# Last spline convolution: row groups of 64 edges, eight picked tiles per block, reordered work

## The edit

The last spline works in two row groups: each matmul of outer products has 64 edges on its rows and 32 x 4 columns, and there are two for a tile, in different rows of PE and different result banks. A spread is [128, 32 x 4], half as wide, and one instruction of DVE makes two tiles of it. The ring of result banks goes from three of one bank to two of two banks, and each bank holds four tiles; to make room, the picks have one result buffer, not two. PE picks 8 tiles (four pairs) of a block and POOL gathers 24. On PE the near shifts of the next block come at tile 12 of the outer products, the turn of the block before at tile 12 as well, and the picks of the third and fourth pair for the next block at tiles 8 and 20. On DVE the first half of the basis and the first spread come before the second half; what it keeps of the picks lies between the spreads. ACT stores the rows of the block before amid the copies.

```diff
@@ -1252,7 +1252,7 @@
         self.near, self.shared, self.gathers = near, shared, gathers
         self.C8, self.V = o.per_tile, o.vb
         self.G = P // fout if fin > 1 else 1
-        self.RG = 2 if shared is not None else 1
+        self.RG = 2 if fin > 1 else 1
         self.CR, self.KR = self.C8 // self.RG, P // self.RG
         self.M = self.G * fout
         self.K, self.J = (125, fin) if fin > 1 else (25, 5)
@@ -1261,6 +1261,8 @@
         self.XS = TB // self.XT
         self.HT = TB // 2
         self.PT = 2
+        self.ST = max(1, 256 // (fin * self.CR)) if fin > 1 else 1
         self.bufs = 3 if near is not None else 2
         self.BT = 512 // (fin * self.CR) if fin > 1 else 1
         self.copies = TB // self.BT * self.RG
@@ -1303,7 +1305,7 @@
         ps = lambda nm, shape: c.enter_context(self.nc.psum_tensor(f"{name}_{nm}", shape, F32))
         if self.fin > 1:
-            self.ps_outer = [[ps(f"ps_outer{k}{r}", [self.K, self.BT, self.fin, self.CR]) for r in range(self.RG)] for k in range(3)]
+            self.ps_outer = [[ps(f"ps_outer{k}{r}", [self.K, self.BT, self.fin, self.CR]) for r in range(self.RG)] for k in range(2)]
         else:
             self.bank = 512 // (self.J * self.C8)
             self.ps_outer = [ps(f"ps_outer{k}", [self.K, min(self.bank, TB - t), self.J, self.C8])
@@ -1353,7 +1355,7 @@
         dve.sem_inc(self.positions, 1)
         dve.sem_inc(self.spreads, 1)
-    def points(self, dve, ch, m, b, turn, first=False):
+    def points(self, dve, ch, m, b, turn, first=False, halves=range(2)):
         nc, far = self.nc, self.far[b]
@@ -1387,7 +1389,15 @@
                 ch.put(nc.vector.tensor_mul(self.pair[:, here, :].rearrange("p t (a b) -> p t a b", a=5),
                                             v[:, here, 0, :].unsqueeze(3).to_broadcast(b55), v[:, here, 1, :].unsqueeze(2).to_broadcast(b55)))
             ch.wait()
-        for k in range(2):
+        self.make_basis(dve, m, halves, first)
+        if self.fin == 1:
+            ch.step(nc.vector.tensor_scalar(far[:, :, 0], self.rec[b][:, :, 0], float(N), None, ALU.is_lt))
+            ch.step(nc.vector.tensor_mul(self.third[:], v[:, :, 2, :], far[:].to_broadcast([P, TB, 5])))
+    def make_basis(self, dve, m, halves, first=False):
+        nc, v = self.nc, self.up[:].rearrange("p (t d) k -> p t d k", d=3)
+        for k in halves:
             if k == 1 or not first:
                 dve.wait_ge(self.products, m * TB + (1 - (1 - k) * self.HT))
@@ -1405,29 +1415,25 @@
                 nc.vector.tensor_mul(self.basis[k][:].rearrange("p t (a b) -> p t a b", a=5),
                                      v[:, ts, 0, :].unsqueeze(3).to_broadcast([P, self.HT, 5, 5]),
                                      v[:, ts, 1, :].unsqueeze(2).to_broadcast([P, self.HT, 5, 5])).then_inc(self.bases, 1)
-        if self.fin == 1:
-            ch.step(nc.vector.tensor_scalar(far[:, :, 0], self.rec[b][:, :, 0], float(N), None, ALU.is_lt))
-            ch.step(nc.vector.tensor_mul(self.third[:], v[:, :, 2, :], far[:].to_broadcast([P, TB, 5])))
-    def spread(self, dve, m, b, steps, apart=None):
+    def spread(self, dve, m, b, steps, apart=None, ahead=False):
         nc = self.nc
         bx = [P, self.XT, self.J, self.CR]
         for s in steps:
-            if s >= 2:
+            if s >= 2 or ahead:
                 dve.wait_ge(self.products, m * TB + ((s - 1) * self.XT + 1))
             if self.fin == 1:
                 nc.vector.tensor_mul(self.spread_to[s % 2][:], self.third[:].unsqueeze(3).to_broadcast(bx),
                                      self.mask[:].unsqueeze(1).unsqueeze(1).to_broadcast(bx)).then_inc(self.spreads, 1)
                 continue
-            bt = [P, self.J, self.CR]
-            for t in range(self.XT):
-                last = nc.vector.tensor_mul(self.spread_to[s % 2][:, t, :, :],
-                                            self.far[b][:, s * self.XT + t, self.col:self.col + self.fin].unsqueeze(2).to_broadcast(bt),
-                                            self.mask[:].unsqueeze(1).to_broadcast(bt))
-                if apart is not None and t < self.XT - 1:
+            bt = [P, self.ST, self.J, self.CR]
+            for t in range(0, self.XT, self.ST):
+                here = self.far[b][:, s * self.XT + t:s * self.XT + t + self.ST, self.col:self.col + self.fin]
+                last = nc.vector.tensor_mul(self.spread_to[s % 2][:, t:t + self.ST, :, :], here.unsqueeze(3).to_broadcast(bt),
+                                            self.mask[:].unsqueeze(1).unsqueeze(1).to_broadcast(bt))
+                if apart is not None and t < self.XT - self.ST:
                     apart.step(last)
             last.then_inc(self.spreads, 1)
@@ -1458,7 +1464,7 @@
         self.nc.tensor.matmul(self.ps_shift[:].rearrange("p t d -> p (t d)"), self.o.mask_t[:],
                               self.shift[b][:].rearrange("c t d -> c (t d)"), start=True, stop=True).then_inc(self.shifts, 1)
-    def outer_products(self, pe, m, third=None):
+    def outer_products(self, pe, m, third=None, next_shifts=None, turn_of=None, late=None):
         ring = len(self.ps_outer)
         for t in range(TB):
             if t % self.HT == 0:
@@ -1472,6 +1478,14 @@
                 pe.wait_ge(self.outers, m + 1)
             if third is not None and t == 2 * self.BT:
                 pe.wait_ge(*third)
+            if next_shifts is not None and t == 12:
+                self.near_shifts(pe, m + 1, *next_shifts)
+            if turn_of is not None and t == self.HT - self.BT:
+                self.turn(pe, turn_of)
+            if late is not None and t in (8, 20):
+                late[0].pick(pe, m + 1, 2 + (t == 20))
             basis, rows = self.basis[t // self.HT], self.spread_to[(t // self.XT) % 2]
             for r in range(self.RG):
                 part = slice(r * self.KR, (r + 1) * self.KR)
@@ -1525,7 +1539,7 @@
         act.sem_inc(self.copied, 1)
         act.sem_inc(self.out, 16)
-    def copy_products(self, act, m, amid=None):
+    def copy_products(self, act, m, amid=None, store=None):
         act.wait_ge(self.made, m + 1)
         if self.fin == 1:
@@ -1536,6 +1550,9 @@
             last.then_inc(self.outers, 1)
             return
         for q in range(TB // self.BT):
+            if store is not None and q == self.HT // self.BT - 1:
+                self.store_rows(act, store)
             if amid is not None and q == 12:
                 amid()
             act.wait_ge(self.products, m * TB + (q * self.BT + self.BT + 1))
@@ -1564,7 +1581,7 @@
-    LOW, HIGH, PAIRS = 4, 7, 3
+    LOW, HIGH, PAIRS = 4, 7, 4
     TILES = 2 * PAIRS
     def __init__(self, nc, c, g, name, width, table):
@@ -1583,14 +1600,10 @@
         self.turned_hot = [sb(f"turned_hot{j}", [P, 2, L, P], BF16) for j in range(self.PAIRS)]
         self.kept = sb("kept", [P, 2, H, width])
         self.ps_turn = c.enter_context(nc.psum_tensor(f"{name}_ps_turn", [P, 2, L, P], BF16))
-        self.ps_pick = [c.enter_context(nc.psum_tensor(f"{name}_ps_pick{k}", [P, 2, H, width], F32)) for k in range(2)]
+        self.ps_pick = c.enter_context(nc.psum_tensor(f"{name}_ps_pick", [P, 2, H, width], F32))
         self.rows_in, self.rec_in, self.split = sem("rows_in"), sem("rec_in"), sem("split")
         self.hots, self.turned, self.copied, self.picked, self.kept_sem = (
             sem(n) for n in ("hots", "turned", "copied", "picked", "kept"))
-    def before(self, j):
-        return j - 2 if j >= 2 else max(k for k in range(self.PAIRS) if k % 2 == j) - self.PAIRS
     def load(self, sp):
         o = self.o
@@ -1637,7 +1650,7 @@
         nc, shape = self.nc, [P, 2, self.HIGH, self.width]
         own = self.own[:, bass.ds(m * self.TILES + 2 * j, 2), :].unsqueeze(3).to_broadcast(shape)
         dve.wait_ge(self.picked, m * self.PAIRS + (j + 1))
-        nc.vector.tensor_mul(self.kept[:], self.ps_pick[j % 2][:], own).then_inc(self.kept_sem, 1)
+        nc.vector.tensor_mul(self.kept[:], self.ps_pick[:], own).then_inc(self.kept_sem, 1)
         dve.wait_ge(self.kept_sem, m * self.PAIRS + (j + 1))
         at = TB - self.TILES + 2 * j
         ch.step(nc.vector.tensor_reduce(far[:, at:at + 2, :], self.kept[:].rearrange("p u a f -> p u f a"), AX.X, ALU.add))
@@ -1657,11 +1670,11 @@
     def pick(self, pe, m, j, first=False):
         pe.wait_ge(self.copied, m * self.PAIRS + (j + 1))
-        if not first or j >= 2:
-            pe.wait_ge(self.kept_sem, m * self.PAIRS + (self.before(j) + 1))
+        if not first or j >= 1:
+            pe.wait_ge(self.kept_sem, m * self.PAIRS + j)
         for u in range(2):
-            to = self.ps_pick[j % 2][:, u, :, :].rearrange("p a f -> p (a f)")
+            to = self.ps_pick[:, u, :, :].rearrange("p a f -> p (a f)")
             for k in range(self.LOW):
                 for part in range(3):
```

(57 more changed lines are left out.)

## The program it belongs to

```python
new_pseudo = jnp.clip(pseudo + t[col] - t[row], 0.0, 1.0)
basis2, idx2 = spline_basis(new_pseudo)         # degree 1, 5 knots in each of 3 dimensions, K = 125
# spline_conv(x, row, col, basis2, idx2, conv_w, conv_b), x: [3125, 32], W: [125, 32, 32]
z = jnp.einsum('ni,kio->nko', x, W).reshape(N * K, Fout)
gathered = z[col[:, None] * K + idx]
msg = jnp.einsum('es,eso->eo', basis, gathered)
out = jax.ops.segment_sum(msg, row, num_segments=N)
return out / jnp.maximum(deg, 1.0)[:, None] + b
```

## The kernel as it stood

| what | value |
|---|---|
| time, median of 3 runs | 6624.84 us (6624.74 to 6632.54) |
| the profiled execution's own time | 6615.53 us |
| its span | 6613.5 us |
| mean granted clock of PE | 0.915 |
| PE busy | 4896.7 us, 74% |
| DVE busy | 4448.0 us, 67% |
| POOL busy | 4293.9 us, 65% |
| ACT busy | 1869.0 us, 28% |

### Profiler output for the unedited kernel

The page is one execution under the profiler, slowest core; times in us unless marked ns, Lnnn a source line. Parts: engine busy times, 40 slices in busy tenths (PEclk is TensorE's granted clock), DMA queues, the critical chain, the costliest instruction groups (busy, mean ns, idle before and its releaser), DMA issues. The chain is left out here.

```text
span 6613.5 us, 105382 instructions
## 1 busy us (share of the span) xinstructions
PE 4896.7 (74%) x34619; PEld 3649.1 (55%) x34619; DVE 4448.0 (67%) x11452; ACT 1869.0 (28%) x3144; POOL 4293.9 (65%) x4319
## 2 busy tenths in 40 slices
PE   5444444575759988888883677999998588888885
PEld 4444444454647766666662444555554466666664
DVE  7555555457878877777761306777776678787775
ACT  1222211346874444444440000000000133333332
POOL 1777777317837777777745255777774677676673
PEclk9999999987889998889896788999999799999997
DMA  4222221114432222222217581111111211111110
GB/s 73 79 79 79 79 79 56 23 33 144 167 129 58 59 57 57 58 57 56 57 42 246 180 287 37 37 38 38 38 37 29 30 20 20 19 19 19 19 19 13
DMA packets 389401, 440.54 MB, mean 67 GB/s; under 512 B 245539, under 2 KB 313104, under 8 KB 388765
## 3 DMA queue, kind: packets, MB, share of 16 engines
q1 hardware_dynamic: 202041, 289.96, 13.9%
q0 software_dynamic: 130592, 126.27, 10.7%
q10 hardware_dynamic: 56528, 21.19, 1.5%
HBM read 355.32 MB, written 82.34 MB: 66 GB/s over the span
## 5 line engine op out<-in xcount | busy, mean ns | idle before, releaser
L886 POOL DMA_INDIRECT ar_far<-att_table,ar_rec x1184 | 1210.6, 1022 | 423.4 <-issue 352.8
L1713 POOL DMA_INDIRECT p_far<-table,p_rec x962 | 958.3, 996 | 464.4 <-issue 284.5
L2540 PE MATMUL g_l_ps_sum<-g_l_row,g_l_of 128*128 128x392 f32 x3224 | 1063.1, 493 | 19.4 <-DVE g_l_of L2491 19.4
L2462 POOL DMA_INDIRECT g_l_got<-table,g_l_index x806 | 811.6, 1007 | 245.6 <-issue 229.1
L550 POOL DMA_INDIRECT rec_r<-so_r_rec,so_r_place x806 | 789.4, 979 | 245.7 <-issue 245.4
L2540 PEld LDWEIGHTS g_l_ps_sum<-g_l_row,g_l_of 128*128 128x128 f32 x3224 | 613.3, 190 | 469.8 <-DVE g_l_of L2491 20.6
L1486 PE MATMUL at_bank<-p_spread,p_basis 64*125 64x256 f32 x4736 | 615.6, 404 | 108.1 <-ACT p_outer L1545 108.1
L505 PE MATMUL so_r_look<-so_r_table,so_r_lo_t 128*128 128x26 f32 x1612 | 424.9, 433 | 313.0 <-DVE so_r_table L447 313.0
L2474 DVE TENSOR_SCALAR g_l_row<-g_l_iota,edge_row 128x784 f32<-128x784 f32 x806 | 500.9, 695 | 207.5 <-PE g_l_ps_sum L2540 207.4
L1486 PEld LDWEIGHTS at_bank<-p_spread,p_basis 64*125 64x125 f32 x4736 | 518.5, 193 | 186.2 <-ACT p_outer L1545 132.6
L1545 ACT COPY p_outer<-at_bank 125x512 f32<-125x512 f32 x1184 | 591.1, 706 | 83.5 <-PE at_bank L1486 82.9
(11 more groups left out here) (493 smaller groups left out, 6800.6 us busy)
## 6 DMA issues: line engine op xcount, KB each, us to landing
adjacent<-ad_by_chunk SPq DMA_DIRECT2D x74, 800.0 KB
so_r_row<-pad_src SPq DMA_DIRECT2D x62, 832.0 KB, 6.3
g_l_counts<-adjacent SPq DMA_DIRECT2D x60, 800.0 KB, 6.8
g_l1d_counts<-adjacent SPq DMA_DIRECT2D x59, 800.0 KB, 6.8
so_r_low<-pad_lo_src SPq DMA_DIRECT2D x62, 416.0 KB, 4.5
ar_far<-att_table,ar_rec POOLq DMA_INDIRECT x1184
p_far<-table,p_rec POOLq DMA_INDIRECT x962
rec_r<-so_r_rec,so_r_place POOLq DMA_INDIRECT x806
```

The lines of the kernel that those rows point to most:

```text
L886: pool.indirect_dma_start(out=self.far[q][:, t, :], out_offset=None, in_=self.g.att_table[:, :], in_offset=bass.IndirectOffsetOnAxis(ap=se ...
L1713: pool.indirect_dma_start(out=sl.far[b][:, t, :], out_offset=None, in_=table[:, :], in_offset=bass.IndirectOffsetOnAxis(ap=sl.rec[b][:, t, ...
L2462: pool.indirect_dma_start(out=got[b][:, j, :], out_offset=None, in_=table[:, :], in_offset=bass.IndirectOffsetOnAxis(ap=index[b][:, j:j + ...
L2540: last = nc.tensor.matmul(ps_sum[k][:], of4[b][:, j, :, :].rearrange("p k f -> p (k f)"), row1[b][:, j, k * COLS:(k + 1) * COLS], start=Fa ...
```

## Timing with the edit

The kernel now needs 2.4% less time.

The changed kernel takes 6467.5 us (median of 8 runs, 6443.76 to 6482.68) against 6624.79 us before (8 runs): a ratio of 0.9763, with a 95% interval of 0.9748 to 0.9777. It is faster by 157 us. The prediction was 6,470 us, with a range of 6,430 to 6,545. All ratios are of fast runs alone; one execution of all, of the kernel with the row groups alone, was slow (7551.85 us at a mean granted clock of 0.702) and is left out.

What follows compares the result with a forecast made beforehand. PE's chain was taken to set the last spline's period, POOL close behind: 36.8 - 8.2 - 3.2 + 3.3 + 3.4 = 32.1 us. Over 36 blocks this gives 169 us, the prologue returns 14: 6,470 us, range 6,430 to 6,545.

Steps and rivals of the forecast that it cites:

- The predicted period: Last spline, steady stretch: a block falls from 36.8 to 32.1 us, 4.7 us less, over 36 blocks.
- Outer products: PE, last spline: two row groups cut them from 14.7 to 11.5 us a block; doubled weight loads limit the gain.
- The waits and the slow pick: PE, last spline: waits before the running sum's turn and for spreads, plus a 5.08 us pick, go: minus 8.2 us.
- new waits, small ones and the shorter ring: Last spline, per block: ring and last copies before the weights add 1.5 us, waits between engines 1.9.
- VectorE was forecast at 25.8 us: DVE, last spline: loses 5.6 us of spreads, gains 2.3 for one more pair, 25.8 us a block, so no bound.
- The fourth pair: PE, last spline: one more pick of 2.73 us and a turn of one-hots of 0.6 add 3.3 us a block.
- The prologue: Start of the last spline: longer with one pick buffer and one more pair twice, giving back 14 us in all.
- GpSimd (POOL) as the floor just below: POOL, last spline: its 24 gathers take 31.0 us a block, just below the forecast 32.1.
- The strongest way to the other side: Last spline: weight loads pace tiles at 0.55 us, picks await their buffer; period 37.2 us, time 6,650; slower had chance 0.03.

## Afterwards

### Why the prediction was right, and which terms were not

**The main cause.** The 157 us are the new order of work and the cheaper outer products (two row groups) together. The order takes away the 4.6 us a block for which TensorE waited before the turn of the running sums; the row groups cut its outer products from 14.7 to 9.1 us a block. Relative to the kernel before, with three pairs picked on TensorE: the new order alone gave a ratio of 0.9845, the two row groups alone (with the single pick buffer that they force) 0.9915, both 0.9778, and both with the fourth pair, which is the change, 0.9763. So by itself the order gains more, about 1.5% against 0.85%; row groups bring 0.7% more on top of it; the fourth pair's last 0.15% lies inside the intervals. The gains of the two parts add up with three pairs (2.4% summed, 2.2% together). With four pairs each is indispensable: the fourth pair alone made the old kernel 1.6% slower, and with four pairs the kernel stayed 0.9% slower than before with row groups but the old order, and 0.8% slower with the new order but one row group.

The shares with three pairs are not what each part is worth to TensorE. GpSimd's 26 gathers need 33.3 to 33.8 us a block, and in both kernels with the new order it stands still for 0.3 us at most in the stretch read, so its pace caps what row groups can add there. And the kernel with row groups alone pays for something else as well: in every third block TensorE stops ahead of the outer products for 2.7 to 3.4 us, in six of ten times with a second stop of 1.1 to 1.9 us behind, and waits for nothing that the profile shows. Its blocks take 33.6 us, every third 40.2; the new order alone has no such stop and takes 34.1 on the average. The changed kernel stops too, 0.7 us a block. TensorE's loop holds three blocks a turn, and the queue q8, which brings instructions, moved 232 to 246 packets in five of the kernels and 141 to 143 in the other three. Three of the five stop like this, a fourth pauses for 1.8 to 2.8 us in the same place, most of it put down to a spread, and the fifth (both parts with three pairs) waits for gathers; none of the three others stops. It may be that the loop's instructions are fetched again at each turn; no run tested it.

What each part does is seen in PE's time per block of the last spline, taken from each kernel's trace in a stretch of the steady state; the period is that of the whole stage, from first to last scan over 36, and its last blocks, without picks, are shorter, so it is less than the sum of the two beside it:

| kernel | period us | PE busy us | PE idle us | ratio |
|---|---|---|---|---|
| before (three pairs) | 36.58 | 30.8 | 5.9 | 1 |
| new order alone | 33.53 | 29.7 | 4.4 | 0.9845 |
| row groups alone | 34.95 | 25.8 | 10.1 | 0.9915 |
| both, three pairs | 32.60 | 24.6 | 8.5 | 0.9778 |
| both, four pairs (the change) | 32.12 | 26.9 | 5.6 | 0.9763 |
| four pairs alone | 39.26 | 33.5 | 6.8 | 1.0164 |
| four pairs, row groups, old order | 37.88 | 28.8 | 10.5 | 1.0093 |
| four pairs, new order, one row group | 37.50 | 33.0 | 5.2 | 1.0082 |

PE is TensorE. Row groups cut its work by 5 us a block, but in the old order 4.1 of them turned into waiting. Its picks waited 7.3 us a block, up to 6.9 at a time, for VectorE to empty the result buffer, since VectorE made the whole basis, the spreads and the scan first; that took the place of the 4.6 us a block before the turn of the sums. The stops in every third block are 1.4 us more. The new order frees the buffer earlier: in the changed kernel that wait is 1.65 us a block. How much of the wait in the old order is the sequence and how much the loss of the second pick buffer was not separated: row groups with two pick buffers would take one result bank more than any of these kernels uses, and were not run.

**The predicted period, right by luck: two errors cancelled.** The sum started from 36.8 us a block in the steady stretch and came to 32.1, a gain of 4.7. Read the same way, the changed kernel takes 32.5, a gain of 4.2 (36.76 to 32.53); from first scan to last it is 36.58 to 32.12, 4.46, as the last blocks gained more. The terms, in the steady stretch:

- Outer products, forecast at 11.5 us a block (minus 3.2), were 9.1 us (minus 5.6). The step that failed was the belief that the doubled weight loads would hold back the pace: a tile was taken at 0.36 us, against 0.47 for the attention stage's tile with twice the columns. 48 matmuls, each with a load of its own, took 3.45 us, 72 ns each. The Trainium skill, "TensorE: Matmul & The Clock Gate", section "LDWEIGHTS (loading the stationary operand)", gives a weight load the number of its columns over 1.2 as its time in ns. An estimate from it is 104 ns for 125 columns and 0.42 us for a tile's four loads; the trace has 0.29 us for a whole tile at a granted clock of 0.96 in the stretch, so it does not agree, and the measurement decides.
- The waits and the slow pick, forecast at minus 8.2 with 3.4 for new waits, small ones and the shorter ring, so minus 4.8 together, came to about minus 2.1: idle time fell only from 5.9 to 5.6 us, a pick became 0.5 us cheaper on the mean (3.43 to 2.95 us; in the block shown one still ran slow after a wait, 4.37 us), and the turn of the sums 0.3. The wait before the turn of the sums did go, 4.6 us a block, as argued. But 1.65 us for the pick buffer, 2.4 for spreads at the picks amid the outer products, 0.9 ahead of outer products (0.7 of it the stops in every third block) and 0.6 for the last copies came in its place. VectorE was forecast at 25.8 us of work a block, below the period and so no bound; it had 26.0, and yet some 4.1 of TensorE's 5.6 idle us are waits for it: its share of busy time says nothing about when it gets to the one thing TensorE needs.
- The fourth pair, forecast at plus 3.3 us of TensorE, was plus 3.6 (2.95 and 0.62).
- In sum minus 4.2 in the stretch: outer products gave 2.4 us more than forecast, waits and slow picks 2.7 less, the fourth pair cost 0.3 more.
- The prologue, forecast at plus 14 us: from the first gather to the first scan it takes 98.1 us against 91.2, plus 6.9.
- In all: 4.46 us over 36 blocks is 160.6, less 6.9, 153.7 us; the forecast was 169 less 14.

**GpSimd (POOL) as the floor just below.** This held. The gathers' own pace was forecast as 31.0 us for 24; 813 gathers with their gaps took 1034.8 us, 30.5 for 24, and POOL waited 2.0 us a block for loads. With 26 gathers left on POOL and everything else changed, DVE waited for gathers in each block and the period stayed at 32.6 us although TensorE had a pick and a turn of one-hots, 3.6 us, less to do.

**The strongest way to the other side** was a pace of 0.55 us a tile set by weight loads, with picks waiting for the one buffer. The waits for the buffer exist, at 1.65 us a block, but a tile took 0.29 us, half of what was feared.

**A theory formed after the result that fell.** TensorE's busy time fell by 5.6 us in outer products while its idle time stayed (5.9 and 5.6 us), which reads as if row groups were the gain and the order nothing. The runs with one part each say otherwise: the order alone gained 1.5%, the row groups alone 0.85%. An idle time that stays level can hide a wait removed and another uncovered by the shorter work.

### What to carry to other kernels

When several engines are close to setting the pace, price each part of a change by its own trace of waits, and ask which wait the shorter work uncovers: here 5 us less on TensorE were worth 1.6 until VectorE's sequence was changed as well. Look at the times of single blocks and not only at their mean: a stop that comes once in a turn of the loop shows there, and a change that adds instructions can bring it. Have the engine that empties a single result buffer do so ahead of its long work. Moving work from one engine to another (the fourth pair) costs in full while the receiver sets the pace (109 us in the old kernel), and here it was merely free once the giver did.

### What the runs showed of the hardware that was not expected

Two row groups with half the columns each ran a tile in 0.29 us against 0.46 on one group, although each tile needs four weight loads instead of two: 32 loads merged in one stretch took 1.82 us, 57 ns each, while the median duration of a single one reads 188 ns before and 184 after. The durations of single loads overlap and do not give the pace. Two copies of 512 columns by ScalarE, from the two banks of a step, took 1.07 us together, where one alone reads 0.59. The timeline of before has 16 tiles in this row:

```profile
5926.07 7.31 PE L1486 MATMUL p_ps_outer<-p_spread,p_basis 128*125 128x256 f32 x32 [1.23 <-DVE p_spread L1427]
```
